# Spreading v over channels: by DRAM and DMA in place of matmuls

## The diff under test

v is written as it is to a DRAM tensor once per layer, and comes back by DMA in groups of four steps, each row of 4 x 112 values (1792 bytes) broadcast to the 16 channels of its head. Two tiles take the groups in turn; the second one is made of the tiles `sx`, `xxx`, `mix_r` and `mix_g`, which are idle in a scan. ScalarE copies v of each step from there to PSUM. The spread matmuls, the 0/1 matrix, its building on ScalarE, and the split of v go. `AHEAD` (the number of heads' columns that a gather writes ahead) goes from 10 to 5. The set of steps that VectorE does for the key and value splits, the nudges and the scheduler's slack are others, so the whole order of the instructions is new.

```diff
-AHEAD = 10
+VJ, NVB = 4, 2
+AHEAD = 5
...
-ON_DVE = {0, 1, 2, 3, 4, 5, 11, 12, 14, 15, 16, 24, 26, 28, 30, 32, 34, 36, 38, 40, 45, 47, 48, 49, 50, 51, 52, 54, 55, 56, 58, 59, 60, 61, 63}
+ON_DVE = {2, 3, 4, 5, 6, 8, 10, 11, 16, 17, 18, 22, 24, 26, 28, 29, 30, 32, 44, 45, 47, 48, 49, 50, 51, 53, 54, 56, 57, 58, 59, 60, 61, 62, 63}
...
-    picked = work("ACT", 3.3, "picked", after=[first["channel"], first["heads"]])
...
-        vh = work("ACT", act(N), "v_hi", layer, of=vp)
-        vl = work("DVE", dve(N), "v_lo", layer, after=[vh], of=vp)
-        vt = work("ACT", act(N), "take", layer, "v", after=[vl], of=vp)
+        vt = work("ACT", act(N), "take", layer, "v", of=vp)
+        v_out = work("SP", moved(224), "v_out", layer, after=[vt])
...
-            spread = work("PE", 2 * N / 2400 + 0.032, "spread", G, after=[vl, scanned[-2] if len(scanned) > 1 else None], bank=True)
-            start = work("ACT", 0.07, "start", G, of=spread)
+            if j % VJ == 0:
+                v_in = work("SP", moved(224 * VJ) * 1.1, "v_in", G // VJ, after=[v_out, ...])
+            start = work("ACT", act(N) + 0.07, "start", G, after=[*starts[-1:], v_in, scanned[-2] if len(scanned) > 1 else None], bank=True)
...
+        spread = [sb(f"v_spread{i}", [P, CT, VJ * L]) for i in range(NVB)]
+        lent = [spread[-1][:, :, :].rearrange("p c t -> p (c t)")[:, i * N:(i + 1) * N].rearrange("p (c t) -> p c t", c=CT) for i in range(4)]
+        sx, xxx = lent[0:2]
...
-            def spread(G, bank):
-                layer, j = divmod(G, HS)
-                q.wait_ge(*VLO.at(layer))
-                q.wait_ge(*PICKED.at(0))
-                claim(bank, (SCANNED, (G,)))
-                e.matmul(ps[:, bank, 0:N], pick[:, j, :], v_hi[:, :, :].rearrange("p c t -> p (c t)"), start=True, stop=False)
-                e.matmul(ps[:, bank, 0:N], pick[:, j, :], v_lo[:, :, :].rearrange("p c t -> p (c t)"), start=False,
-                         stop=True).then_inc(*SPREAD.mark(G))
+            def start(G, bank):
+
+                scan_bank[G] = freed[bank]
+                freed[bank] = ((SCANNED, (G,)),)
...
             def start(G, bank):
-                q.wait_ge(*SPREAD.at(G))
+                for of, key in scan_bank[G]:
+                    q.wait_ge(*of.at(*key))
                 q.wait_ge(*FIRST["s0"].at("s0"))
+                q.wait_ge(*V_IN[G // VJ % NVB].at(G // VJ))
+                e.activation(four(bank)[:, :, 1:L], v_of(G), ACT.Copy)
                 e.activation(four(bank)[:, :, 0], s0_t[:, :, G % HS], ACT.Copy).then_inc(*START.mark(G))
...
+            def v_out(layer):
+                q.wait_ge(*TAKEN.at(layer, "v"))
+                e.dma_start(v_rows[layer].rearrange("c p t -> p c t"), v[:, :, :]).then_inc(*V_OUT.mark(layer))
+
+            def v_in(i):
+                layer, j = divmod(VJ * i, HS)
+                q.wait_ge(*V_OUT.at(layer))
+                if i % NVB == NVB - 1:
+                    for name in MIX_ORDER:
+                        q.wait_ge(*MIXED.at(layer, name))
+                    for name in ("r", "g"):
+                        q.wait_ge(*PROD.at(("R", layer, name)))
+                if i >= NVB:
+                    q.wait_ge(*START.at(VJ * (i - NVB + 1) - 1))
+                rows = v_rows[layer].rearrange("c (h j) t -> c h j t", j=HS)[:, :, j:j + VJ, :].rearrange("c h j t -> c h (j t)")
+                for ct in range(CT):
+                    e.dma_start(spread[i % NVB][:, ct, :], rows[ct].unsqueeze(1).broadcast_to([HPT, HS, VJ * L])).then_inc(*V_IN[i % NVB].mark(i))
```

More of the change, by code:

```diff
@@ L216, in __init__ @@
             of.readers.append(self)
-FIRST_LOADS = [("xT", 224), ("x", 224), ("vec", 149), ("ctx0", 188), ("ctx1", 188), ("ctx2", 188), ("ctx3", 188), ("ident", 64), ("tok", 768), ("rows", 32), ("channel", 8),
+FIRST_LOADS = [("xT", 224), ("x", 224), ("vec", 149), ("ctx0", 188), ("ctx1", 188), ("ctx2", 188), ("ctx3", 188), ("ident", 64), ("tok", 768), ("rows", 32),
                ("heads", 64), ("s0", 64), ("shift", 64)]
@@ L384, in works @@
         x.after.append(first[t])
-    x.after.append(picked)
     slots = [work("ACT", 0.14, "bias_slots", 0, after=[first["vec"]])]
@@ L413, in works @@
     small_used = []
-    gathered = []
+    gathered, starts = [], []
     scanned = []
@@ L425, in works @@
         tanh = work("ACT", 0.47, "tanh", layer, after=[rows_out], of=hid)
-        mixx, small_used = {}, []
+        mixx, small_used, mixes = {}, [], []
         for name in MIX_ORDER:
@@ L430, in works @@
             small_used.append(mix)
+            mixes.append(mixed)
             mixx[name] = work("POOL", pool(N), "mixx", layer, name, after=[mixed])
@@ L456, in works @@
             G = HS * layer + j
-            spread = work("PE", 2 * N / 2400 + 0.032, "spread", G, after=[vl, scanned[-2] if len(scanned) > 1 else None], bank=True)
-            start = work("ACT", 0.07, "start", G, of=spread)
-            kv = work("DVE", dve(N), "kv", G, after=[start, kt], of=spread)
-            scan = work("DVE", dve(2 * N), "scan", G, after=[kv, decay, gathered[-NBUF] if len(gathered) >= NBUF else None], of=spread)
+            if j % VJ == 0:
+                v_in = work("SP", moved(224 * VJ) * 1.1, "v_in", G // VJ, after=[v_out, *([*mixes, rp, gp] if G // VJ % NVB == NVB - 1 else []), scanned[-VJ * (NVB - 1) - 1] if len(scanned) > VJ * (NVB - 1) else None])
+            start = work("ACT", act(N) + 0.07, "start", G, after=[*starts[-1:], v_in, scanned[-2] if len(scanned) > 1 else None], bank=True)
+            starts.append(start)
+            kv = work("DVE", dve(N), "kv", G, after=[start, kt], of=start)
+            scan = work("DVE", dve(2 * N), "scan", G, after=[kv, decay, gathered[-NBUF] if len(gathered) >= NBUF else None], of=start)
             scanned.append(scan)
@@ L563 @@
 FILL = ("kv_load", "kv_hi", "kv_lo", "kv_product", "kv_take")
[L564 to L578, removed]
@@ L579 @@
-SLACK = {"PE": 1.3, "ACT": 1.5, "DVE": 1.2, "POOL": 0.1, "port": 2.1, "SP": 0.6, "fill": 5.0}
+NUDGE = {('aff', ('ln1', 1)): 1.5, ('aff_act', ('ln1', 1)): -1.5, ('ctx_hi', 3): 1.5, ('exp', 3): -3, ('exp', 7): -6, ('first_load', 'xT'): -6,
+         ('gather', 27): 1.5, ('in_hi', ('M', 1, 'out'), 0): 4.5, ('in_hi', ('R', 0, 'fr'), 0): 12, ('in_hi', ('R', 1, 'o'), 0): -12,
+         ('in_lo', ('M', 2, 'out'), 0): -30, ('in_lo', ('X', 0, 3, 'o'), 0): -12, ('inv3', 24): -12, ('inv3', 29): 12, ('kv', 17): 6, ('kv', 5): 1.5,
+         ('kv_hi', 30): -12, ('kv_hi', 40): 6, ('kv_lo', 25): 12, ('kv_lo', 61): 6, ('kv_load', 0): 6, ('kv_load', 35): 30, ('kv_load', 5): -12,
+         ('kv_product', 11, 0): 1.5, ('kv_product', 11, 1): 1.5, ('kv_product', 11, 2): 1.5, ('kv_product', 16, 0): -3, ('kv_product', 21, 1): -1.5,
+         ('kv_product', 21, 2): -1.5, ('kv_product', 22, 2): -6, ('kv_product', 24, 1): 12, ('kv_product', 24, 2): 12, ('kv_product', 26, 2): 3,
+         ('kv_product', 26, 3): 3, ('kv_product', 28, 0): -6, ('kv_product', 37, 2): 6, ('kv_product', 39, 0): -12, ('kv_product', 39, 1): -13.5,
+         ('kv_product', 41, 2): 6, ('kv_product', 45, 0): -12, ('kv_product', 45, 1): -12, ('kv_product', 45, 2): -12, ('kv_product', 49, 1): 6,
+         ('kv_product', 49, 2): 6, ('kv_product', 49, 3): 6, ('kv_product', 51, 3): -6, ('kv_product', 58, 0): 3, ('kv_product', 58, 1): 3,
+         ('kv_product', 58, 2): 3, ('kv_product', 58, 3): 3, ('kv_product', 59, 0): 6, ('kv_product', 59, 2): 6, ('kv_product', 59, 3): -6,
+         ('kv_product', 62, 1): -12, ('kv_product', 8, 2): 6, ('kv_take', 26, 3): 3, ('kv_take', 27, 3): 12, ('kv_take', 39, 2): 1.5,
+         ('kv_take', 7, 2): 1.5, ('load', 14): -1.5, ('load_part', 0, 1): 6, ('load_part', 0, 2): 6, ('max', 0): -6, ('max', 18): 3, ('max', 3): -3,
+         ('mix', 0, 'r'): -30, ('mix', 0, 'v'): -30, ('mix', 1, 'r'): -30, ('mixx', 1, 'g'): 6, ('neg', 0): 3, ('neg', 12): -3, ('neg', 20): 12,
+         ('neg', 21): 6, ('product', ('X', 0, 1, 'q')): 12, ('product_part', 1, 3): -1.5, ('recv', 29): 12, ('scan', 7): 12, ('score', 0, 1, 2): 30,
+         ('score', 0, 3, 3): 3, ('score', 1, 2, 2): 1.5, ('shift', ('ln1', 1)): -6, ('start', 15): 1.5, ('start', 16): -6, ('start', 24): -3,
+         ('start', 3): 1.5, ('start', 6): 3, ('start', 7): -6, ('start', 9): 1.5, ('turned', 13): 1.5, ('v_in', 13): -12, ('w_hi', 20): 3,
+         ('w_hi', 33): -1.5, ('w_hi', 35): -6, ('w_hi', 37): 1.5, ('w_hi', 50): 6, ('w_lo', 0): -6, ('w_lo', 66): 3, ('w_lo', 71): 1.5,
+         ('w_load', 18): 6, ('w_load', 22): 3, ('w_load', 25): -3, ('weigh', 0, 3, 3): -12, ('wide_product', 45): 6, ('wide_product', 69): 1.5,
+         ('wide_product', 75): -3, ('x_bias', 1): -3, ('x_mlp',): 1.5, ('xn', ('ln1', 0), 0): 4.5, ('xn', ('ln1', 0), 1): 4.5,
+         ('xn', ('ln2', 1), 1): -1.5, ('xxx', 0): 12, ('yn', 0, 1): -12, ('yn', 1, 0): -6}
@@ L582, in ordered @@
+SLACK = {"PE": 0.5, "ACT": 1.1, "DVE": 0.2, "POOL": 2.0, "port": 2.9, "SP": 0.4, "fill": 4.0}
 def ordered(steps):
@@ L656, in placed @@
```

(52 more changed lines are left out.)

## The computation

```python
def step(s, inp):
    k_l, v_l, w_l, r_l = inp
    a = k_l[..., :, None] * v_l[..., None, :]
    out = jnp.einsum('bhs,bhst->bht', r_l, faaaa * a + s)
    s_new = a + w_l[..., None] * s
    return (s_new, out)
...
_, outs = jax.lax.scan(step, s0, seq)
y = outs.transpose(1, 0, 2, 3)
```

## The kernel as it stood

| | before |
|---|---|
| time, median of 3 runs | 428.08 us |
| profiled execution: its own time | 428.19 us |
| profiled execution: span of the slowest core | 426.4 us |
| TensorE matmuls busy | 414.7 us (97%) |
| VectorE busy | 251.8 us (59%) |
| ScalarE busy | 209.0 us (49%) |
| GpSimd busy | 106.6 us (25%) |
| DMA moved | 68.48 MB, mean 161 GB/s |
| chain that ended last | TensorE 86%, DMA 5%, VectorE 3%, ScalarE 3% |

### Profiler output for the unedited kernel

How to read it: one execution, slowest core, us unless ns; L and a number is a source line. 1 busy time by engine, 2 the same in 40 slices (tenths; PEclk the granted TensorE clock), 3 DMA queues, 4 the chain that set the end, 5 groups by cost and what they waited for, 6 DMA issues and landing times.

```text
span 426.4 us, 6987 instructions; the slowest of 8 cores (419.2 to 426.4 us)
## 1 busy us (share of the span) xinstructions
PE 414.7 (97%) x2641; PEld 360.4 (85%) x2641; DVE 251.8 (59%) x514; ACT 209.0 (49%) x476; POOL 106.6 (25%) x89
## 2 busy tenths in 40 slices
PE   9799999999999999999999999999999999999896
PEld 4687789999898889999989888978989989686784
DVE  0331462569878665559778686468247345866452
ACT  1348261533285751523376663367457234674752
POOL 0000463167455044248625040000112100000100
PEclk9899997999999999999999999999999999999999
DMA  7999956751245745542233778244556404334881
GB/s 180 244 259 317 314 154 160 242 204 26 71 117 159 248 124 153 178 165 51 56 100 101 228 205 289 100 153 119 150 148 189 170 38 135 138 122 118 185 267 46
DMA packets 28246, 68.48 MB, mean 161 GB/s; under 512 B 3730, under 2 KB 4914, under 8 KB 25266
## 3 DMA queue, kind: packets, MB, share of 16 engines
q1 hardware_dynamic: 28212, 68.03, 53.3%
HBM read 67.77 MB, written 0.25 MB: 160 GB/s over the span
## 4 chain that ended last, share of the span: by engine, by line
PE 86%; DMA 5%; DVE 3%; ACT 3%; SPq 2%; POOL 0%; issue 0%
PE ps L998 29%; PE ps L941 18%; PE ps L978 11%; PE ps L1104 6%; PE ps L1140 5%; PE ps L1120 5%; DMA weights<-weights 2%; DMA wide_raw<-weights 2%; PE ps L1126 2%; PE ps L1091 2%; PE ps L1054 2%; PE ps L1092 2%; ACT pick L1167 1%; PE ps L953 1%; SPq L1669 1%; PE ps L1041 1%
## 5 line engine op out<-in xcount | busy, mean ns | idle before, releaser
L1378 DVE TENSOR_TENSOR wide_lo<-wide_raw,wide_hi 128x512 fp32r<-128x512 f32 x70 | 47.9, 701 | 22.7 <-ACT wide_hi L1207 22.5
L1207 ACT ACTIVATE wide_hi<-wide_raw 128x512 fp32r<-128x512 f32 x70 | 43.2, 626 | 15.0 <-DMA wide_raw<-weights 7.6
L1612 POOL TENSOR_TENSOR kv_lo<-kv_raw,kv_hi 128x512 fp32r<-128x512 f32 x16 | 24.4, 1526 | 91.5 <-ACT kv_hi L1213 91.5
L998 PE MATMUL ps<-ctx_hi,kv_hi 128*128 128x376 f32 x128 | 46.0, 360 | 1.1 <-DVE ctx_lo L1412 1.0
L1213 ACT ACTIVATE kv_hi<-kv_raw 128x512 fp32r<-128x512 f32 x39 | 24.6, 630 | 44.6 <-PE ps L998 38.6
L941 PEld LDWEIGHTS ps<-sx,weights 128*128 128x128 f32 x384 | 43.9, 192 | 1.4 <-DVE sx L1432 1.0
L941 PE MATMUL ps<-sx,weights 128*128 128x112 f32 x384 | 44.6, 275 | 0.1
L998 PE MATMUL ps<-ctx_lo,kv_hi 128*128 128x376 f32 x128 | 43.1, 337 | 0.0
L998 PE MATMUL ps<-ctx_hi,kv_lo 128*128 128x376 f32 x128 | 42.9, 335 | 0.0
L998 PE MATMUL ps<-kv_hi,ctx_hi 128*128 128x512 f32 (+1 forms) x96 | 40.6, 423 | 0.0
L998 PE MATMUL ps<-kv_lo,ctx_hi 128*128 128x512 f32 (+1 forms) x96 | 37.8, 394 | 0.0
(11 more groups left out here) (223 smaller groups left out, 894.1 us busy)
## 6 DMA issues: line engine op xcount, KB each, us to landing
weights<-weights SPq DMA_DIRECT2D x23, 1024.0 KB, 5.7
wide_raw<-weights SPq DMA_DIRECT2D x76, 256.0 KB, 4.2
kv_raw<-kv_weights SPq DMA_DIRECT2D x39, 256.0 KB, 3.3
keys<-kv_weights SPq DMA_DIRECT2D x13, 256.0 KB, 4.6
values<-kv_weights SPq DMA_DIRECT2D x12, 256.0 KB, 3.6
weights<-weights SPq DMA_DIRECT2D x8, 256.0 KB, 9.6
values<-ctx_tok SPq DMA_DIRECT2D x1, 768.0 KB, 10.1
keys<-ctxT SPq DMA_DIRECT2D x4, 188.0 KB, 8.7
```

The costliest lines, as they stand in the source:

```text
L998: m = e.matmul(rows, a, b, start=begins and j == 0, stop=ends and j == 2)
L1207: e.activation(w_hi[W_PAIR[n]][:, :], w_raw[n % NWRAW][:, :], ACT.Copy).then_inc(*W_HI.mark(n))
L1378: e.tensor_tensor(w_lo[W_PAIR[n]][:, :], w_raw[n % NWRAW][:, :], w_hi[W_PAIR[n]][:, :].bitcast(F32), ALU.subtract).then_inc(*W_LO.mark(n))
L1612: e.tensor_tensor(kv_w_lo[n % NPAIR][:, :], kv_raw[KV_RAW_AT[n]], hi[:, :].bitcast(F32), ALU.subtract).then_inc(*KV_LO["POOL"].mark(n))
```

## Forecast, written ahead of the run

The prediction took TensorE, busy throughout both scan stretches at full clock, to bound the kernel where the change acts. Savings of 13 + 1 - 3 = 11 us gave a forecast of 417 us, range 410 to 427.

## Timing with the edit

The edit cost 4.4% of the run time.

The kernel after takes 447.22 us (median of 4 runs, 445.49 to 448.03), against 428.42 us for the kernel before in the same comparison: 1.0437 times as long, 95% interval 1.04 to 1.0474.

A forecast was written before the change was run, and what follows sets the result against it.

The forecast's parts named there:

- taking the spread matmuls away saves TensorE 13 us: In the scan stretches: the two 448-column products spreading v, made 32 times, hold TensorE 0.41 us each time, 13 us in all.
- narrower gathers 1 us: In the scan stretches: fewer gather columns save at most 1 us, as gathers go by their eight weight loads.
- ScalarE's copies of v: Work added off TensorE: copies into PSUM at 0.54 us, 16 costing 8.7 us a layer; ScalarE has room.
- v's trip takes 6 to 8 us and shows as some 2 us a layer: Before each layer's scan: the first group's store and load, 2.6 us or more each, mostly hidden behind later-ready work.
- The sum: Over the whole kernel: 13 us for spread matmuls plus 1 for gathers minus 3 gives 11 us saved.
- the scan stretch keeps its length and filler moves into it: Scans keep VectorE's 1.64 us pitch; key and value products mostly fill the freed 0.41 us a step, shortening later PE-bound stretches.
- The way to the other side: In the scans: VectorE and GpSimd splits lag, slots stay idle, v's two trips delay 4 us each: 436 us; slower 0.10.

## Looking back

### Why the prediction was wrong

**Main cause.** The scans wait for v's trip through DRAM (its store and the loads that bring it back), and so does TensorE's filler, the products of the last layer's keys and values. With all stores and loads of v kept but no scan step waiting for them (each step then copies the unspread v, so the spreading is left out), the kernel took 424.69 us, 0.9876 times the kernel before (0.9815 to 0.9938), against 447.22 us with the wait.

**That taking the spread matmuls away saves TensorE 13 us, and narrower gathers 1 us: right in kind, somewhat high.** A slowest core's span can be split into TensorE's idle time, the part that the clock took (span x (1 - mean granted clock)), and the rest, which is work at full clock. This is an estimate, since idle time at a low clock is counted in both.

| us | span | idle | taken by the clock | rest |
|---|---|---|---|---|
| before | 426.4 | 11.7 | 426.4 x 0.014 = 6.0 | 408.7 |
| after | 446.0 | 27.4 | 446.0 x 0.047 = 21.0 | 397.6 |
| after, no step waits for v | 420.2 | 15.7 | 420.2 x 0.013 = 5.5 | 399.0 |

Work fell by 11 us where 14 were forecast. The narrower gathers brought nothing that shows: from its start to that of the next matmul a gather took 0.71 us before (96.81 to 97.52) and 0.72 us after (230.76 to 231.48). Meanwhile idle time grew by 15.7 us and the clock's part by 15.0, which turns it into a span 19.6 us longer. ScalarE's copies of v, the work added, were sized right: 0.53 us each against 0.54.

**That v's trip takes 6 to 8 us and shows as some 2 us a layer: this is the step that failed.** The sum took 3 us off for it, where 2 us a layer make 4, and had no term for any group but the first. ScalarE, which copies v for each scan step, waited 21.2 us for it instead: 4.9 and 5.2 us in layer 0, 7.7 and 3.4 us in layer 1, ahead of the first and the second group of each. From the store's issue to the first copy of v it took 16.9 us in layer 0 (69.19 to 86.06) and 18.6 us in layer 1 (188.88 to 207.50), and the next group came 13.5 us after the first in layer 0 (99.55), so the scans stood still again; its loads were issued only at 85.45, behind seven other loads in SyncE's program, and took 14.1 us. Both legs were priced by one small load, 2.6 us for 256 KB, from a stretch where the DMA share was 0.25.

- The store took 7.2 and 8.5 us. It meets the weight loads for the next products: in layer 0 two of 1 MB had been issued in the 4 us ahead of it. Made again when DMA was quiet it took 2.3 us. On a queue of its own, issued by ScalarE, it still took 7.2 us, against 7.9 (both medians of the two stores on the slowest core), so it isn't its place in the queue that makes it long. The Trainium skill ("DMA: Bandwidth & Descriptors", section "Issuing engines are not separate DMA queues") says that DMAs of different issuing engines "will ultimately run on the same 16 DMA engines and interleave with each other"; these two numbers agree.
- The four loads of a group took 9.6 and 10.1 us, and 7.1 to 8.4 us when quiet: their length is mostly their own. Running alone they hold the DMA engines at a mean share of 0.52 and move 179 to 203 GB/s, where a stretch of the kernel after with other loads beside them reached a share of 1.01 and 344 GB/s. The loads go over 8 heads outermost, each row to 16 channels. The Trainium skill ("DMA: Bandwidth & Descriptors", section "Why a DMA increments its semaphore by 16 and not by 1") has a DMA's engine count follow from the slowest dimension of each of its two patterns, as the largest number up to 16 that divides both. From that, 8 heads and 128 partitions give 8 engines of 16, an estimate; the share of 0.52 agrees. No run here changed that dimension, so this cause of the loads' length is not shown.

**That the scan stretch keeps its length and filler moves into it: right between the stalls, wrong about them.** The pitch within a group stayed at 1.64 us. Filler did move ahead: the last scan began 36.4 us later (208.0 to 244.4), yet the end came only 19.6 us later, so 16.8 us were given back. But the waiting copy sits in ScalarE's program ahead of the next split of key and value weights, so in the stall the filler ran dry: TensorE stood idle 6.03 us, released by GpSimd's half of a split that had waited 11.88 us for ScalarE's.

**What was not in the sum: the clock.** After the two stalls the granted clock was near 0.5 of full, the lower of its two levels (1.2 of 2.4 GHz), for 10.6 and 16.4 us. With the idle time filled by unused matmuls and the wait left in place, the kernel took 444.21 us, 1.032 times the kernel before (1.0252 to 1.0388): (1.0437 - 1.032) x 428 = 5 us better. Its cores that kept a clock of 0.998 or more spanned 427.1 to 430.6 us, against 413.3 to 415.9 us for cores at that clock without the wait. So a good part of the loss, some 14 us with the price of the unused work, stands without the low clock. Whether the clock's own part is more than these 5 us, about a quarter of the loss, stays open, as the filling held TensorE for longer (some 13 us) than it had stood idle (10.8 us).

**The way to the other side** was named: idle slots and two late trips, 436 us, with a chance of 0.10 for slower. It had the direction, at less than half the size (8 of 19 us). Its late trips were the cause, but 4 us each was too little; and the splits of the keys and values for the filler did keep up, until the wait for v held them: without the wait TensorE was busy throughout in the scans.

**What stays open.** Without the wait the gain is 5 us, not the 11 forecast. On the slowest cores idle time is still 4 us above that of before, and the first scan starts at 80.0 to 84.0 us over the cores where it started at 74.0 to 79.1: in ScalarE's program the first copy of v for a scan stands behind the copy of the gate, the last product ahead of the scan (on the slowest core that ran from 82.24 us, the copy of v from 82.68). The order that was laid for a late v may thus hold the scans back, but that wasn't tried on its own. That run also doesn't show what a shorter trip would bring, as its scan steps wait for none.

### What to carry to other kernels

Price a trip through DRAM at the moment it happens, as the store and the load that meet the traffic then in flight, and not by a small load from a quiet stretch; and look at what share of the DMA engines a broadcast load reaches (0.52 here). When a wait moves to another engine, list what stands behind it in that engine's program: if the filler for the bottleneck does, the filler stops exactly when it is needed. A stall of a few us on TensorE can cost more than itself, as the clock may be low after it.

### What the runs showed of the hardware that was not expected

- A broadcast load of 8 rows to 16 partitions each ran at a DMA share of 0.52 and 179 to 203 GB/s with nothing beside it.
- A 224 KB store took 2.3 us when DMA was quiet. When it met 1 MB loads it took 5.9 to 7.9 us on their queue and 6.0 to 7.7 us on another (medians of the two stores of each core).
- After TensorE stood idle for 3.1 us (layer 0) and 6.0 us (layer 1), its granted clock was 0.53 and 0.50 in stretches of 10.6 and 16.4 us, in which it was busy almost without a gap. With a gather made four times again in the idle time of layer 0, one core's TensorE was busy with it for 3.25 us and idle for 0.27, and the clock behind fell to 0.50 all the same.
